# The last expert unit and the last tile's way out in halves of 256 columns

## Chip, cores and metric

The kernel runs on one core of one Trainium2 chip. The metric is the time of one execution on the device in microseconds (us); the median of three runs stands for a kernel. Engines: TensorE (PE in the rows; its weight loads are PEld), VectorE (DVE), ScalarE (ACT), GpSimd (POOL) and SyncE (SP), whose queue issues the DMAs.

## What is computed

One block with linear attention and a mixture of experts over 8 sequences of 1024 tokens, 128 features each. Cut to what matters here:

```python
x = x + ga * attention(layernorm(x) * (1 + ca) + sa)
h = layernorm(x) * (1 + cb) + sb
scores = sigmoid(h @ gate_w.T + lb_bias); topw, topi = top_k(scores, 2)
for e in range(8):                      # every expert on every token
    y = silu(h @ gw[e].T) * (h @ uw[e].T) @ dw[e].T
    out = out + where(token chose e, y * wmean[e], 0)
out = out + shared_mlp(h)
x = x + gb * out
```

The change touches only the very end of the last two statements: the last expert unit of the last tile, and the way of that tile's sum into the output.

## The kernel before

The attention part fills some 60% of the time at the start and is not touched. The expert part works on 16 tiles of 512 tokens (two per batch row `b`; TILES = 16). Two experts of width 64 make one unit of 128 hidden features, the shared network is the fifth (`SH` = 4), so there are UPR = 10 units per row and 80 in all. The first two units of a row are the shared ones of its two tiles, then come four for the first tile and four for the second. A text that speaks of unit n means the n-th of the 80; unit 79 is the last one. `expert_row` exists once per engine and is called for row 0, in a loop for rows 1 to 6, and once more for row 7.

Every float32 product is made of three matmuls on parts: high weights by high data, low weights by high data, high weights by low data. For one unit:

- TensorE, `gate_up` (lines 706 to 720, matmuls in lines 702 to 704): three 512-column matmuls into a gate bank (`ps_t` or `ps_a`) and three into an up bank (`ps_q` or `ps_i`), three units ahead.
- ScalarE, `silu` (line 943), from the gate bank.
- VectorE, `masked_up` (line 1270): multiplies the up bank by the choice mask; `hidden` (line 1278): the product with silu's output, into `hid`.
- ScalarE, `hidden_hi` (line 948): rounds `hid` to the 32-bit matmul type, into `hid_hi`.
- GpSimd, `hidden_lo` (line 497): `hid_lo` = `hid` - `hid_hi`.
- TensorE, `down` (lines 729, 730 and 732): two matmuls on `hid_hi`, then, once the low part is there (`lo_done`), the one on `hid_lo`, all added up in `ps_o[0]` (`ps_s`) or `ps_o[1]` (`ps_c[0]`).

`hid`, `hid_hi` and `hid_lo` have two buffers each; a unit waits for the down matmuls of the unit two before it (`down_done`).

When a tile's five units are summed up, ScalarE scales the bank by `gb_row` into `o_sb` (`out`, line 955), TensorE transposes it in four blocks of 128 into `ps_x`, which is `ps_c[1]` (`back`, line 740), VectorE adds it to `x_all` (`finish`, line 1285), and SyncE stores the tile, 256 KB (`store_out`, line 344). Each engine runs its instructions in the order in which they are written; between engines there are only semaphore waits. In the last row, VectorE has `finish` for tile 14 behind unit 78 and ahead of unit 79, and `finish` for tile 15 at the very end. GpSimd runs row 0 in straight code and rows 1 to 7 in a loop. SyncE ends by waiting until all stores have landed (line 380).

Of the kernel before, what the change touches and what calls it, by code (L numbers as in the profile page):

```python
# [13 lines left out]
P = 128  # L14
# [21 lines left out]
def adaln_block(nc, x_in, wq, bq, wk, bk, wv, bv, wo, bo, gate_w, lb_bias, eg_w, eu_w, ed_w,  # L36
# [10 lines left out]
    with ExitStack() as ctx:  # L47
# [63 lines left out]
        def sa(name, shape, dt=F32):  # L111
# [93 lines left out]
            gbT_ps gb_done logits_exp router sel_done selT_ps selT_done tot_ps wm_done dwhi_done dwlo_done  # L205
            g_done u_done silu_done mask_done hid_done hi_done lo_done down_done osb_done gbrow_done back_done fin_done""".split()
        s = {n: sem(n) for n in names}
# [24 lines left out]
        SH = UNITS - 1  # L232
        UPR = 2 * UNITS

        PARTS = (0, NCH - CPB, NCH)
# [49 lines left out]
        def _(sp):  # L285
# [83 lines left out]
            for b in range(B):  # L369
# [5 lines left out]
                if b < B - 1:  # L375
                    spread_mask(2 * b + 3)
            store_out(TILES - 1)
            for half in range(2):
                sp.wait_ge(h2_stored[half], 32 * B)
            sp.wait_ge(out_stored, 16 * TILES)  # L380


        @block.gpsimd
        def _(pool):
# [115 lines left out]
            for i in range(UPR):  # L500
                hidden_lo(i, i)
            with pool.Fori(1, B) as b:
                for i in range(UPR):
                    hidden_lo(b * UPR + i, i)


        @block.tensor
        def _(pe):
# [213 lines left out]
            def down(n, u, out_no, ob, j, first, last_):  # L722
# [4 lines left out]
                if first:  # L727
# [5 lines left out]
                   skip_group_check=True).then_inc(s["down_done"], 1)  # L733

            def back(out_no, ob):

                pe.wait_ge(s["osb_done"], out_no + 1)
                wait_count(pe, "fin_done", out_no)
                for j in range(4):
                    last = nc.tensor.transpose(ps_x[:, ts(j, P)], o_sb[:, ob, ts(j, P)], ident[:])  # L740
                last.then_inc(s["back_done"], 1)
# [14 lines left out]
            def expert_row(b, first_row, last_row):  # L756
                for i in range(UPR):
                    n = b * UPR + i
                    t, u = unit(i)
                    if first_row and i == 2:  # L760
                        pe.wait_ge(s["dwhi_done"], 1)
                        pe.wait_ge(s["dwlo_done"], 1)
                    down(n, u, b * 2 + t, t, i, u == SH, u == SH - 1)
                    if first_row and i == 0:
# [21 lines left out]
            expert_row(B - 1, False, True)  # L786
            back(TILES - 1, 1)


        @block.scalar  # L790
        def _(act):
# [153 lines left out]
            def hidden_hi(n, j):  # L945
                act.wait_ge(s["hid_done"], n + 1)
                wait_count(act, "down_done", n - 1)
                A(hid_hi[:, j % 2, :], hid[:, j % 2, :], ACT.Copy).then_inc(s["hi_done"], 1)  # L948

            def out(out_no, ob, downs, gb):  # L950

                act.wait_ge(s["down_done"], downs)

                wait_count(act, "back_done", out_no if ob == 1 else out_no - 1)
                A(o_sb[:, ob, :], ps_o[ob][:], ACT.Identity, scale=gb)\
                    .then_inc(s["osb_done"], 1)
# [11 lines left out]
            def expert_row(b, first_row, last_row):  # L968
                for i in range(UPR):
# [4 lines left out]
                    if first_row and i == 2:  # L974
                        act.wait_ge(s["wm_done"], 1)
                        A(dw_hi[:, 0:SH, :], dw[:, 0:SH, :], ACT.Copy).then_inc(s["dwhi_done"], 1)
                    hidden_hi(n, i)
                    if first_row and i == 0:
# [15 lines left out]
            expert_row(B - 1, False, True)  # L994
            out(TILES - 1, 1, UPR * B, gb_row[:])


        @block.vector
        def _(dve):
# [274 lines left out]
            def hidden(n, j):  # L1274
# [4 lines left out]
                    .then_inc(s["hid_done"], 1)  # L1279

            def finish(tile):

                dve.wait_ge(s["back_done"], tile + 1)
                xs = x_all[:, bass.ds(tile * 512, 512)]
                V.tensor_tensor(xs, xs, ps_x[:], ALU.add).then_inc(s["fin_done"], 1)
# [24 lines left out]
            def expert_row(b, first_row, last_row):  # L1310
                for i in range(2 if first_row else 0, UPR):
                    n = b * UPR + i
                    masked_up(b, i)
                    hidden(n, i)
# [4 lines left out]
                    if i == 2 and not first_row:  # L1319
                        finish(b * 2 - 1)  # L1320
                    if i == 8:
                        finish(b * 2)
# [4 lines left out]
            expert_row(B - 1, False, True)  # L1327
            finish(TILES - 1)

# [28 lines left out]
```

## Time and profile before

| what | value |
|---|---|
| median of three runs | 506.48 us (506.12 to 508.31) |
| the profiled execution's own time | 505.79 us |
| its span, first to last instruction | 504.1 us |
| TensorE busy | 95% of the span |
| VectorE / ScalarE / GpSimd busy | 83% / 63% / 68% |
| mean granted TensorE clock | 0.976 of full speed |

The profile is one execution. Its span is 1.69 us shorter than its time. TensorE is busy nearly everywhere, except in the last fortieth of the span, where its share falls to a half. Rows of a timeline have, in this order: start in us, duration in us, engine, line of the kernel, operation, output and input by their names, and shapes, with an engine's idle time before it and its releaser in brackets. A matmul's end is modelled.

### The profile page before, as it was taken

What the parts mean: (1) busy time and instruction counts of PE and PEld (TensorE: products, weight loads), DVE (VectorE), ACT (ScalarE), POOL (GpSimd) and SP (SyncE); (2) the same over time, 40 slices, a digit from 0 to 9 for tenths busy, and PEclk for the clock granted to TensorE, in tenths of its full rate; (3) what the DMA queues carried; (4) which work ended last, traced back from release to release, by engine and by line L of the source; (5) the groups of instructions that cost most, each with busy time, mean ns of one, the idle gap of its engine ahead of it and who ended that gap; (6) DMA issues with size and microseconds to landing.
All of it is one profiled execution on the core that took longest, in us unless ns stands there. A gap on an engine that the chain in (4) does not pass through costs nothing.

```text
span 504.1 us, 10266 instructions
## 1 busy us (share of the span) xinstructions
PE 480.9 (95%) x2451; PEld 361.4 (72%) x2454; DVE 419.4 (83%) x1080; ACT 319.3 (63%) x918; POOL 345.0 (68%) x430
## 2 busy tenths in 40 slices
PE   7899999999999999999999977899999999999995
PEld 3567777777777777777777753568888888888883
DVE  7699999999999999999999996875666657565573
ACT  3356777777777777777777655355565565555553
POOL 3687888787887887887878845256655656566653
PEclk9899999999999999999999985999999999999998
DMA  4083101100110111011101102413233332422311
GB/s 137 1 244 88 42 2 42 44 19 27 43 43 3 42 44 44 1 44 44 42 2 44 42 3 80 98 42 64 64 84 74 69 87 62 83 61 65 76 49 42
DMA packets 34340, 27.49 MB, mean 55 GB/s; under 512 B 3547, under 2 KB 30070, under 8 KB 34294
## 3 DMA queue, kind: packets, MB, share of 16 engines
q1 hardware_dynamic: 34294, 26.97, 19.5%
q8 instruction: 18, 0.29, 0.3%
q14 instruction: 28, 0.23, 0.1%
HBM read 14.24 MB, written 4.33 MB: 37 GB/s over the span
## 4 chain that ended last, share of the span: by engine, by line
POOL 43%; PE 33%; issue 21%; DVE 1%; ACT 1%; POOLq 1%; DVEq 0%
POOL kv L428 24%; POOL rstd L409 7%; POOL lo_w L448 5%; PE ps_c L732 2%; PE ps_s L732 2%; PE ps_t L702 2%; PE ps_t L703 2%; PE ps_t L704 2%; PE ps_q L703 2%; PE ps_q L704 2%; PE ps_a L703 2%; PE ps_q L702 2%; PE ps_a L702 2%; PE ps_a L704 2%; PE ps_c L729 2%
## 5 line engine op out<-in xcount | busy, mean ns | idle before, releaser
L497 POOL TENSOR_TENSOR hid_lo<-hid,hid_hi 128x512 fp32r<-128x512 f32 x80 | 103.4, 1293 | 82.5 <-ACT hid_hi L948 79.6
L578 PE MATMUL ps_c<-kv,tri 128*128 128x384 f32 (+1 forms) x384 | 127.2, 451 | 0.0
L428 POOL TENSOR_TENSOR kv<-qk,v_aug 128x1024 f32<-128x1024 f32 x64 | 126.1, 1970 | 1.5 <-DVE qk L1035 1.5
L1043 DVE TENSOR_TENSOR prod<-ps_c,qk 128x384 f32<-128x384 f32 x192 | 98.3, 539 | 0.0
L1086 DVE TENSOR_REDUCE red<-prod 128x144 f32<-128x1152 f32 x64 | 85.0, 1328 | 0.0
L578 PEld LDWEIGHTS ps_c<-kv,tri 128*128 128x128 f32 x384 | 63.6, 191 | 29.6 <-issue 10.5
L948 ACT ACTIVATE hid_hi<-hid 128x512 fp32r<-128x512 f32 x80 | 50.1, 627 | 6.8 <-DVE hid L1278 5.5
L539 PE MATMUL ps_a<-w_qkv,hT 128*128 128x384 f32 x128 | 52.4, 492 | 0.0
L943 ACT ACTIVATE silu_g<-ps_t 128x512 f32<-128x512 f32 x40 | 23.9, 597 | 41.4 <-PE ps_t L704 41.4
L828 ACT ACTIVATE xn<-x_all,nmr,rstd 128x128 f32<-128x128 f32 x64 | 31.6, 493 | 20.0 <-POOL nmr L414 20.0
L839 ACT ACTIVATE v_aug<-ps_a 128x128 f32<-128x128 f32 x64 | 24.9, 389 | 24.9 <-PE ps_a L539 24.7
L1270 DVE SCALAR_TENSOR_TENSOR ps_q<-mask,ps_q 128x512 f32<-128x512 bf16 x32 | 22.3, 696 | 20.3 <-PE ps_q L704 20.2
L943 ACT ACTIVATE silu_g<-ps_a 128x512 f32<-128x512 f32 x40 | 23.9, 598 | 23.2 <-PE ps_a L704 22.5
L440 POOL TENSOR_TENSOR s_bd<-s_full,head_mask 128x144 f32<-128x144 f32 x56 | 27.4, 490 | 14.7 <-ACT s_full L876 14.7
L1278 DVE TENSOR_TENSOR hid<-silu_g,ps_i 128x512 f32<-128x512 f32 x40 | 27.4, 685 | 11.1 <-POOL hid_lo L497 8.7
L403 POOL TENSOR_TENSOR ve<-agg,eps 128x4 f32<-128x4 f32 (+1 forms) x36 | 7.9, 219 | 41.3 <-DVE agg L1019 41.3
L409 POOL TENSOR_TENSOR rstd<-ve,half_m 128x4 f32<-128x4 f32 (+1 forms) x36 | 33.8, 939 | 2.8
L876 ACT ACTIVATE s_full<-ps_s 128x144 f32<-128x144 f32 x56 | 16.2, 290 | 29.6 <-PE ps_s L588 29.6
L813 ACT ACTIVATE xn<-x_all,nmr,rstd 128x128 f32<-128x128 f32 x64 | 31.5, 492 | 5.5 <-POOL nmr L414 5.5
L890 ACT ACTIVATE hT<-ps_t,mod 128x128 f32<-128x128 f32 x64 | 29.3, 457 | 5.4 <-PE ps_t L623 4.5
L868 ACT ACTIVATE h2T_w<-ps_t,mod 128x128 f32<-128x128 f32 x64 | 30.2, 472 | 2.4 <-PE ps_t L566 2.1
L448 POOL TENSOR_TENSOR lo_w<-h2T_w,hi_w 128x128 fp32r<-128x128 f32 x64 | 29.2, 457 | 3.5 <-ACT hi_w L870 3.2
(216 smaller groups left out, 1299.9 us busy)
## 6 DMA issues: line engine op xcount, KB each, us to landing
mask<-choices SPq DMA_DIRECT2D x32, 256.0 KB, 5.6
x_all<-in_L_attn_x_dram SPq DMA_DIRECT2D x8, 512.0 KB, 6.6
h_hi<-hi_w SPq DMA_DIRECT2D x16, 256.0 KB, 2.3
h_lo<-lo_w SPq DMA_DIRECT2D x16, 256.0 KB, 2.4
out_dram<-x_all SPq DMA_DIRECT2D x16, 256.0 KB, 2.3
wmod_sb<-in_L_wmod_dram SPq DMA_DIRECT2D x1, 384.0 KB
gl<-L_ffn_expert_gate_w_dram SPq DMA_DIRECT2D x4, 64.0 KB, 2.9
gl<-n_L_ffn_expert_up_w_dram SPq DMA_DIRECT2D x4, 64.0 KB, 2.0
```

The lines of the kernel that those rows point to most:

```text
L409: nc.gpsimd.tensor_tensor(rstd[:, par, lo:hi], ve[:, lo:hi], half_m[:, lo:hi], ALU.pow)\
L428: nc.gpsimd.tensor_tensor(kv[:, c2 % 2, :].rearrange("p (m h d) -> p m h d", h=HEADS, m=HD), k_b.broadcast_to(shape), v_b.broadcast_to(shape),
L448: nc.gpsimd.tensor_tensor(lo_w[:, c8, :], h2T_w[:, c8 % 2, :], hi_w[:, c8, :].bitcast(F32), ALU.subtract).then_inc(s["h2w_free"], 1)
L497: nc.gpsimd.tensor_tensor(hid_lo[:, j % 2, :], hid[:, j % 2, :], hid_hi[:, j % 2, :].bitcast(F32), ALU.subtract).then_inc(s["lo_done"], 1)
L539: mm(ps_a[:, 0:3 * P], hT[:, c1 % 2, :], w_qkv[:], start=False, stop=True)\
L578: last = mm(ps_c[k][:, 0:w], tri[:], kv[:, c3 % 2, k * BANKW:k * BANKW + w], start=True, stop=True)
L813: A(xn[:, c % 2, :], x_all[:, ts(a, P)], ACT.Identity, bias=nmr[:, par, col:col + 1], scale=rstd[:, par, col:col + 1]).then_inc(s["xn_done ...
L828: A(xn2[:, j, :], x_all[:, bass.ds((2 * b * CPB + 2 * (c - 7)) * (P // 2), P)], ACT.Identity, bias=nmr[:, par, 2 + j:3 + j], scale=rstd[:, ...
L943: A(silu_g[:, j % 2, :], ps_g[j % 2][:], ACT.Silu).then_inc(s["silu_done"], 1)
L948: A(hid_hi[:, j % 2, :], hid[:, j % 2, :], ACT.Copy).then_inc(s["hi_done"], 1)
L1043: V.tensor_tensor(prod[:, cols].rearrange("p (m x) -> p m x", x=P), ps_c[k][:, 0:BANKW].rearrange("p (m x) -> p m x", x=P), qk[:, c3 % 4, ...
L1086: V.tensor_reduce(red[:], prod[:].rearrange("p (r d) -> p r d", d=HD), AX_X, ALU.add)\
```

## The change

Unit 79 and tile 15 are handled by functions of their own, in two halves of 256 columns:

- TensorE: `last_down` waits per half for `hid_hi` and makes four matmuls on it (two per half), then waits per half for VectorE's low part (`last_lo`) and makes two more. `last_back` transposes two blocks per half, the first half into `ps_x`, the second into `ps_g[0]` (`ps_t`), each as soon as its half is copied.
- ScalarE: `last_hi` and `last_out` are the rounding and the scaled copy in two instructions each.
- VectorE: `last_hidden` has masking and product in halves and then makes the low part as well, in halves. `finish` of tile 14 comes only after it. `last_finish` adds tile 15 in two halves.
- GpSimd: no low part for unit 79. Its loop covers rows 1 to 6, and the nine low parts of the last row are written out.
- SyncE: the last tile is stored in two DMAs of 128 KB, each behind its own half of the addition.

```diff
+        LAST = UPR * B - 1
@@ block.sync
-            store_out(TILES - 1)
+            for half in range(2):
+                sp.wait_ge(s["fin_done"], TILES + half)
+                sp.dma_start(out_rows[B - 1, 1][:, 2 * half:2 * half + 2],
+                             x_all[:, ts(2 * (TILES - 1) + half, 256)].rearrange("p (c d) -> p c d", d=D))\
+                    .then_inc(out_stored, 16)
...
@@ block.gpsimd
-            with pool.Fori(1, B) as b:
+            with pool.Fori(1, B - 1) as b:
                 for i in range(UPR):
                     hidden_lo(b * UPR + i, i)
+            for i in range(UPR - 1):
+                hidden_lo((B - 1) * UPR + i, i)
@@ block.tensor
+            def last_down():
+
+                for half in range(2):
+                    pe.wait_ge(s["hi_done"], LAST + 1 + half)
+                    cols = ts(half, 256)
+                    mm(ps_o[1][:, cols], dw_hi[:, SH - 1, :], hid_hi[:, LAST % 2, cols], start=False, stop=False,
+                       skip_group_check=True)
+                    mm(ps_o[1][:, cols], dw_lo[:, SH - 1, :], hid_hi[:, LAST % 2, cols], start=False, stop=False,
+                       skip_group_check=True)
+                for half in range(2):
+                    cols = ts(half, 256)
+                    pe.wait_ge(s["last_lo"], half + 1)
+                    last = mm(ps_o[1][:, cols], dw_hi[:, SH - 1, :], hid_lo[:, LAST % 2, cols], start=False, stop=True,
+                              skip_group_check=True)
+                last.then_inc(s["down_done"], 1)
+
+            def last_back():
+
+                pe.wait_ge(s["fin_done"], TILES - 1)
+                for half in range(2):
+                    pe.wait_ge(s["osb_done"], TILES + half)
+                    for j in range(2 * half, 2 * half + 2):
+                        last = nc.tensor.transpose((ps_x, ps_g[0])[half][:, ts(j, P)], o_sb[:, 1, ts(j, P)],
+                                                   ident[:])
+                    last.then_inc(s["back_done"], 1)
+
...
-                    down(n, u, b * 2 + t, t, i, u == SH, u == SH - 1)
+                    if last_row and i == UPR - 1:
+                        last_down()
+                    else:
+                        down(n, u, b * 2 + t, t, i, u == SH, u == SH - 1)
...
-            back(TILES - 1, 1)
+            last_back()
@@ block.scalar
+            def last_hi():
+                act.wait_ge(s["down_done"], LAST - 1)
+                for half in range(2):
+                    act.wait_ge(s["hid_done"], LAST + 1 + half)
+                    A(hid_hi[:, LAST % 2, ts(half, 256)], hid[:, LAST % 2, ts(half, 256)], ACT.Copy)\
+                        .then_inc(s["hi_done"], 1)
+
+            def last_out(gb):
+                act.wait_ge(s["back_done"], TILES - 1)
+                act.wait_ge(s["down_done"], LAST + 1)
+                for half in range(2):
+                    A(o_sb[:, 1, ts(half, 256)], ps_o[1][:, ts(half, 256)], ACT.Identity, scale=gb)\
+                        .then_inc(s["osb_done"], 1)
+
...
@@ block.vector
+            def last_hidden():
+
+                halves = [ts(half, 256) for half in range(2)]
+                up = ps_u[LAST % 2]
+                dve.wait_ge(s["u_done"], LAST + 1)
+                for half, cols in enumerate(halves):
+                    V.scalar_tensor_tensor(out=up[:, cols], in0=mask[:, 1, SH - 1, cols], scalar=1.0,
+                                           in1=up[:, cols], op0=ALU.add, op1=ALU.mult).then_inc(s["mask_done"], 1)
+                dve.wait_ge(s["silu_done"], LAST + 1)
+                dve.wait_ge(s["lo_done"], LAST - 1)
+                for half, cols in enumerate(halves):
+                    dve.wait_ge(s["mask_done"], TILES * SH + half)
+                    V.tensor_tensor(hid[:, LAST % 2, cols], silu_g[:, LAST % 2, cols], up[:, cols], ALU.mult)\
+                        .then_inc(s["hid_done"], 1)
+                dve.wait_ge(s["down_done"], LAST - 1)
+                for half, cols in enumerate(halves):
+                    dve.wait_ge(s["hi_done"], LAST + 1 + half)
+                    V.tensor_tensor(hid_lo[:, LAST % 2, cols], hid[:, LAST % 2, cols],
+                                    hid_hi[:, LAST % 2, cols].bitcast(F32), ALU.subtract).then_inc(s["last_lo"], 1)
+
+            def last_finish():
+
+                for half in range(2):
+                    dve.wait_ge(s["back_done"], TILES + half)
+                    xs = x_all[:, ts(2 * (TILES - 1) + half, 256)]
+                    V.tensor_tensor(xs, xs, (ps_x, ps_g[0])[half][:, ts(half, 256)], ALU.add).then_inc(s["fin_done"], 1)
...
+                    if last_row and i == UPR - 1:
+                        last_hidden()
+                        finish(TILES - 2)
+                        break
...
-                    if i == 8:
+                    if i == 8 and not last_row:
                         finish(b * 2)
```

## Rows read from the trace of the kernel before

**Rows 1.** The page's first line.
```profile
span 504.1 us, 10266 instructions
```

**Rows 2.** Chain of waits, in order of time: start us, us, what.
```profile
481.05 0.44 PE ps_c L740 x4
...
497.26 1.28 POOL hid_lo L497
...
499.13 0.70 ACT o_sb L955
499.87 0.67 PE ps_c L740 x4
500.56 0.69 DVE x_all L1285
```

**Rows 3.** Timeline of all engines, 493.6 to 497.6 us.
```profile
493.64 0.39 PE L704 MATMUL ps_i<-h_lo,uw_hi 128*128 128x512 f32 x1
...
494.51 0.69 DVE L1285 TENSOR_TENSOR x_all<-x_all,ps_c 128x512 f32<-128x512 f32 x1 [1.11 <-PE ps_c L740]
...
494.57 1.29 POOL L497 TENSOR_TENSOR hid_lo<-hid,hid_hi 128x512 fp32r<-128x512 f32 x1 [0.22 <-ACT hid_hi L948]
494.78 0.39 PE L732 MATMUL ps_c<-hid_lo,dw_hi 128*128 128x512 f32 x1
...
495.11 0.69 DVE L1270 SCALAR_TENSOR_TENSOR ps_i<-mask,ps_i 128x512 f32<-128x512 bf16 x1
...
495.84 0.69 DVE L1278 TENSOR_TENSOR hid<-silu_g,ps_i 128x512 f32<-128x512 f32 x1
...
495.91 0.50 PE L732 MATMUL ps_c<-hid_lo,dw_hi 128*128 128x512 f32 x1 [0.28 <-POOL hid_lo L497]
496.56 0.63 ACT L948 ACTIVATE hid_hi<-hid 128x512 fp32r<-128x512 f32 x1 [2.06 <-DVE hid L1278]
...
497.24 0.49 PE L729 MATMUL ps_c<-hid_hi,dw_hi 128*128 128x512 f32 x1 [0.82 <-ACT hid_hi L948]
...
497.57 0.39 PE L730 MATMUL ps_c<-hid_hi,dw_lo 128*128 128x512 f32 x1
```

**Rows 4.** Groups by line and shape: count, busy us, mean ns of one, idle before.
```profile
L1035 DVE SCALAR_TENSOR_TENSOR qk<-e_qk,ps_a 128x256 f32<-128x256 f32 x64 | 26.1, 407 | 3.0 <-ACT e_qk L842 2.8
...
L931 ACT ACTIVATE kv<-ps_c 128x512 f32<-128x512 f32 x1 | 0.6, 594 | 0.0
...
L923 ACT ACTIVATE kv<-ps_c 128x256 f32<-128x256 f32 x1 | 0.4, 372 | 0.0
```

**Rows 5.** Timeline, two ScalarE instructions in a row at 492 us.
```profile
491.78 0.68 ACT L955 ACTIVATE o_sb<-ps_s,gb_row 128x512 f32<-128x512 f32 x1
...
492.35 0.63 ACT L948 ACTIVATE hid_hi<-hid 128x512 fp32r<-128x512 f32 x1
```

**Rows 6.** DMAs: issue durations, timeline, landing times; last stretch's DMA share and GB/s.
```profile
L344 SPq DMA_DIRECT2D out_dram<-x_all x3: 373/377/378, 482.2 to 501.3; - x3
...
474.18 1.24 SPq L287 DMA_DIRECT2D mask<-choices  x2
...
mask<-choices SPq DMA_DIRECT2D x32, 256.0 KB, 5.6
...
out_dram<-x_all SPq DMA_DIRECT2D x16, 256.0 KB, 2.3
...
502.00:504.10 2.10, 0.50 0.44 125
```

**Rows 7.** Timeline where the last row begins, TensorE and GpSimd.
```profile
478.81 0.40 PE L729 MATMUL ps_s<-hid_hi,dw_hi 128*128 128x512 f32 x1
...
480.24 1.29 POOL L497 TENSOR_TENSOR hid_lo<-hid,hid_hi 128x512 fp32r<-128x512 f32 x1 [1.45 <-ACT hid_hi L948]
...
481.79 0.39 PE L732 MATMUL ps_c<-hid_lo,dw_hi 128*128 128x512 f32 x1
```

More of the change, by code:

```diff
@@ L205, in adaln_block @@
             gbT_ps gb_done logits_exp router sel_done selT_ps selT_done tot_ps wm_done dwhi_done dwlo_done
-            g_done u_done silu_done mask_done hid_done hi_done lo_done down_done osb_done gbrow_done back_done fin_done""".split()
+            g_done u_done silu_done mask_done hid_done hi_done lo_done down_done last_lo osb_done gbrow_done back_done fin_done""".split()
         s = {n: sem(n) for n in names}
@@ L376, in _ @@
                     spread_mask(2 * b + 3)
-            store_out(TILES - 1)
+            for half in range(2):
[3 more added lines that the diff above has]
+                    .then_inc(out_stored, 16)
             for half in range(2):
                 sp.wait_ge(h2_stored[half], 32 * B)
-            sp.wait_ge(out_stored, 16 * TILES)
+            sp.wait_ge(out_stored, 16 * (TILES + 1))
         @block.gpsimd
@@ L976, in expert_row @@
                         A(dw_hi[:, 0:SH, :], dw[:, 0:SH, :], ACT.Copy).then_inc(s["dwhi_done"], 1)
-                    hidden_hi(n, i)
+                    if last_row and i == UPR - 1:
+                        last_hi()
+                    else:
+                        hidden_hi(n, i)
                     if first_row and i == 0:
@@ L994, in _ @@
             expert_row(B - 1, False, True)
-            out(TILES - 1, 1, UPR * B, gb_row[:])
+            last_out(gb_row[:])
         @block.vector
@@ L1312, in expert_row @@
                     n = b * UPR + i
+                    if last_row and i == UPR - 1:
+                        last_hidden()
+                        finish(TILES - 2)
+                        break
                     masked_up(b, i)
@@ L1327, in _ @@
             expert_row(B - 1, False, True)
-            finish(TILES - 1)
+            last_finish()
 _INS = ['L0_attn_x', 'L0_attn_Wq', 'L0_attn_bq', 'L0_attn_Wk', 'L0_attn_bk', 'L0_attn_Wv', 'L0_attn_bv',
```

## The prediction

> **What bounds the kernel now.** I read the page's span first [rows 1], then the end of the chain of waits, then a timeline of all engines over the last 8 us. The chain says that the last 7 us are a single file: VectorE's product, ScalarE's rounding, GpSimd's subtraction, TensorE's last matmul, ScalarE's copy, four transposes, VectorE's addition, the store [rows 2]. Up to the last gate and up matmuls (the third up matmul starts at 493.64 and lasts 0.39 [rows 3]) TensorE runs without a gap, so nothing ahead of 494 can be won or lost by this change as long as no engine is delayed there. I number the ten units of the last row 70 to 79; 79 is the last one.
>
> The reader is to see three things in rows 3. First, the masking of unit 79 (line 1270) could start at 494.07, when its up matmuls end, but starts at 495.11: VectorE stood in the addition of the tile ahead (line 1285), which waited for that tile's transposes until 494.51. Second, TensorE holds unit 78's last matmul until 495.91, because GpSimd's low part of 78 runs from 494.57 to 495.86 [rows 3]. That is not touched by the change. Third, from there every stage waits for the whole of the stage before: ScalarE 496.56, TensorE 497.24, GpSimd 497.26 to 498.54, TensorE right behind it, ScalarE 499.13, TensorE 499.87, VectorE 500.56 to 501.25 [rows 2, 3]. The store is issued at 501.3, lands 2.3 us later, at 503.6 [rows 6], and the span closes at 504.1.
>
> **Durations for 256 columns.** VectorE: an operation of the masking's kind with one PSUM operand on 128x256 takes 0.41 us [rows 4]; the next starts 0.09 before its end, so 0.32 after its start, as the masking at 495.11 starts 0.60 after an addition of 0.69 [rows 3]. ScalarE: a copy from PSUM to 128x256 takes 0.37 [rows 4]; the wide copy with the scale of gb_row takes 0.69 [rows 2], and the next instruction starts 0.57 after its start [rows 5]. A copy without scale takes 0.59 for 512 columns and 0.37 for 256 [rows 4], so 256 columns are worth 0.22. The half of the wide copy lies between 0.37 and 0.69; I take 0.69 - 0.22 = 0.47 for it and 0.57 - 0.22 = 0.35 from start to start. The rounding's half: 0.63 [rows 3] less 0.22, 0.41, and 0.30 apart. TensorE: 512-column matmuls follow each other every 0.23 and each is done 0.39 after its start; 128-column transposes, which load new weights each, follow each other every 0.11 (four in 0.44 [rows 2]). A 256-column matmul is not in this trace in this type; between 0.11 and 0.23 I take 0.12, because 512 columns in 0.23 leave 0.11 for 256 and the transposes show that a weight load fits in 0.11. After a wait the first matmul costs 0.11 more (497.24 to 497.57 is 0.33 [rows 3]). A handover between engines costs 0.03 to 0.06 [rows 2, 3].
>
> The Trainium skill ("TensorE: Matmul & The Clock Gate", Back-to-back issue gap, and LDWEIGHTS) gives N/2.4 + 2.5 ns, so 109 ns for 256 columns, beside 107 ns for loading 128 columns of weights. By it the pace would be 0.11 instead of 0.12 and the sum 0.05 us better; it says nothing of this 32-bit type in halves, so the rows' bounds stay.
>
> **The change, part by part.** Masking: its two halves start at 494.07 and 494.39, since nothing stands ahead of them on VectorE any more. Product: halves at 494.71 (done 495.12) and 495.03 (done 495.44). It waits for the low part of 77, long done. Rounding: it must also wait until unit 77's last matmul has read the buffer: that starts at 494.78 and is done at 495.17 [rows 3]. So halves at 495.21 (done 495.62) and 495.51 (done 495.92). Low part: VectorE instead of GpSimd, so 1.28 [rows 2] becomes two operations of 0.41: 495.66 (done 496.07) and 495.98 (done 496.39).
>
> TensorE now is what comes last: unit 78's last matmul starts at 495.91, so unit 79's four high matmuls start at 496.24, .36, .48 and .60, and the two low ones at 496.72 and 496.84. Their inputs are there at 496.12 and 496.44, so these waits cost nothing. The last is done 0.28 after its start (0.39 less 0.11), at 497.12; before it was 499.09, 0.04 ahead of the copy at 499.13. That is 1.97 us, of which the early masking and the low part on VectorE give all; two more matmuls and smaller pieces cost only TensorE's pace.
>
> Copy: halves at 497.16 (done 497.63) and 497.51 (done 497.98). Transposes: four take 0.67 after the wait [rows 2], two take 0.45: 497.68 to 498.13 and 498.03 to 498.48; they write two different banks, so the second pair doesn't wait for the first addition. Addition: 498.16 (done 498.57) and 498.51 (done 498.92). Before it was done at 501.25: 2.33 us earlier.
>
> Stores: the first half is issued at 498.62. One issue of SyncE lasts 0.38 [rows 6], so the second comes at 499.06 with 0.06 for the wait between them, not at 498.97; at worst 0.62 apart, as two mask loads are (1.24 for both [rows 6]), at 499.24. Against 501.3 this is 2.24 (2.06 to 2.33). From issue to landing the 256 KB store takes 2.3; its data take 0.92 of it (0.44 of the 2.1 us from 502.00 [rows 6]), so 128 KB need 0.46 less if all else stays: 1.84. Between 1.84 and 2.3 I take 2.05, the middle, since half of that stretch may not shrink with the bytes: a gain of 0.25 (0 to 0.46).
>
> For the store, the Trainium skill ("DMA: Bandwidth & Descriptors", the fixed part of some 2 us and bytes / 436 GB/s; its rules for authors say to coalesce small transfers) speaks against splitting. By its rate half the bytes save 0.30 us, and the second issue's fixed part runs beside the first, so the sum would be 0.05 us better than mine, 2.54.
>
> The addition of the tile ahead moves behind the two low parts: 496.30 to 496.99. Its store goes from about 495.2 to 497.04. It lands 2.3 later, at 499.3, and the first half, issued at 498.62, moves its data in the last part of its own time to landing, so the two hardly meet. On SyncE it stands ahead of the last stores and has 1.2 us left. The last transposes wait for this addition too, at 497.68: 0.69 left. If that cover were gone, each tenth beyond would be on the path. GpSimd's last row becomes straight code of nine subtractions; it costs nothing unless the code is late (below).
>
> **The sum.** 2.24 + 0.25 = 2.49 us, bounds by the parts: 0.55 less if a matmul half takes 0.23 (five steps of 0.11), 0.25 less for a slow landing, 0.18 less for the issue; 0.3 more for the best store. So 1.5 to 2.8, with 0.3 each way for handovers and ScalarE's halves. Against the profiled execution's own 505.79 (span 504.1, 1.69 around it) it gives 503.3, span 501.6. The median of the three runs shown, 506.48, lies 0.69 higher, and I forecast for it 504.0.
>
> **Rivals.**
> A. The narrow pieces are dear: half matmuls at 0.2 to 0.23, ScalarE's copy near its full 0.69. For it: no narrow matmul of this type is in the trace. Against: transposes at 0.11. Gain 1.3 to 2.0, 504.5 to 505.2. Chance 13%.
> B. Stores take the place: the second waits behind the first and lands no sooner than 2.3 after an issue at 499.24 or later, gain 2.06 or less, so 504.4 to 504.9. Chance 7%.
> C. The end is cheaper than I take it: landing in 1.84 and issue at 498.97, and transposes of the second half that start with loaded weights. Gain 2.8 to 3.2, 503.3 to 503.7. Chance 15%.
> D. Slower: GpSimd leaves its loop one row sooner and runs the last row as straight code. If that code has to be fetched then, the low part of unit 70 (at 480.24 [rows 7], done 481.53) is late, and TensorE stops. TensorE's matmul on it starts at 481.79 [rows 7], so 0.26 is free. It decides from a stall of about 0.26 + 2.49 = 2.75 us; one as long as the mask loads take from issue to landing, 5.6 [rows 6], gives 506.48 - 2.49 + 5.3 = 509.3. Against it: TensorE leaves its own loop at 478.81 with no idle time [rows 7]. Chance 5%.
> The rest, 60%, is the forecast's case, 503.6 to 504.4.
>
> **How the numbers follow.** A measurement of this kernel can tell about 0.5%, 2.53 us, from no change; my sum lies right at it. The forecast's case I split in half, 30% each side. Faster by over 0.5%: 30 + 15 = 45%. Within: 30 + 13 + 7 = 50%. Slower: 5%. The range reaches from C's lower end to A's upper end and 0.3 for the spread of medians: 503.2 to 505.5; out of it lies D and little more.
>
> **What would show it.** In the changed kernel: the first masking half near 494.07; high matmul halves of unit 79 from 496.24 at about 0.12 apart; no wait of the low matmuls for VectorE; down finished near 497.1; the additions near 498.2 and 498.5; two store issues 0.45 apart and a landing about 2.05 after the second; GpSimd unchanged up to unit 78. Wrong it would be if TensorE waited for last_lo (then VectorE's halves or ScalarE's are dearer), if additions end later than 499.2, or if the span of the part before 493 changed.

## The result, and the profile after

The changed kernel takes 502.36 us (median of 5 runs, 502.24 to 503.65) against 506.48 (505.77 to 508.31, 5 runs); the ratio is 0.9921, 95% interval 0.9898 to 0.9944. That is 4.1 us, where 2.5 were forecast. The profiled execution took 502.24 us, its span is 500.5, against 505.79 and 504.1 [rows 1]: 3.55 us between these two. The medians are 0.57 further apart, since 506.48 lies 0.69 above its profiled execution and 502.36 only 0.12.

Read the tail first. Timeline of the changed kernel, all engines, from the last up matmul on:

```profile
492.58 0.39 PE L711 MATMUL ps_i<-h_lo,uw_hi 128*128 128x512 f32 x1
...
493.01 0.76 DVE L1340 SCALAR_TENSOR_TENSOR ps_i<-mask,ps_i 128x256 f32<-128x256 bf16 x2 [0.68 <-PE ps_i L711]
...
493.68 0.74 DVE L1346 TENSOR_TENSOR hid<-silu_g,ps_i 128x256 f32<-128x256 f32 x2
...
494.19 0.72 ACT L990 ACTIVATE hid_hi<-hid 128x256 fp32r<-128x256 f32 x2 [0.76 <-PE ps_c L739]
494.71 0.76 DVE L1351 TENSOR_TENSOR hid_lo<-hid,hid_hi 128x256 fp32r<-128x256 f32 x2 [0.28 <-ACT hid_hi L990]
...
494.85 0.50 PE L739 MATMUL ps_c<-hid_lo,dw_hi 128*128 128x512 f32 x1 [0.28 <-POOL hid_lo L502]
...
495.19 0.28 PE L747 MATMUL ps_c<-hid_hi,dw_hi 128*128 128x256 f32 x1
...
495.31 0.28 PE L749 MATMUL ps_c<-hid_hi,dw_lo 128*128 128x256 f32 x1
...
495.67 0.39 PE L754 MATMUL ps_c<-hid_lo,dw_hi 128*128 128x256 f32 x2
...
496.16 0.84 ACT L997 ACTIVATE o_sb<-ps_c,gb_row 128x256 f32<-128x256 f32 x2 [1.25 <-PE ps_c L754]
...
496.77 0.41 PE L764 MATMUL ps_c<-ident,o_sb 128*128 128x128 f32 x2 [0.72 <-ACT o_sb L997]
...
497.22 0.42 DVE L1359 TENSOR_TENSOR x_all<-x_all,ps_c 128x256 f32<-128x256 f32 x1 [1.16 <-PE ps_c L764]
497.56 0.41 DVE L1359 TENSOR_TENSOR x_all<-x_all,ps_t 128x256 f32<-128x256 f32 x1
497.67 0.89 SPq L380 DMA_DIRECT2D out_dram<-x_all  x2
```

These rows answer to [rows 3] and [rows 2]. The last up matmul ends at 492.58 + 0.39 = 492.97; before it was 494.03. From there to the end of the span is what I call the tail: 500.5 - 492.97 = 7.53 us, and 504.1 - 494.03 = 10.07 before. So 2.54 us were won in the tail and 1.06 ahead of it. A span is printed to a tenth, so the difference of two such tails is good to 0.1. An execution's own time, printed to a hundredth, less the end of its last up matmul gives 505.79 - 494.03 = 11.76 and 502.24 - 492.97 = 9.27, a gain of 2.49 us; I call this the tail by own time. In the tail TensorE waits for GpSimd's low part of unit 78 until 494.85, then runs six half matmuls without a wait, 0.12 apart; both low halves were there before it reached them (VectorE is done with them at 494.71 + 0.76 = 495.47, TensorE comes to them at 495.67). Groups by line and shape of the changed kernel, and its last stores (mean ns of one; issue durations; KB and us to landing):

```profile
L997 ACT ACTIVATE o_sb<-ps_c,gb_row 128x256 f32<-128x256 f32 x2 | 0.8, 470 | 1.2 <-PE ps_c L754 1.2
L1340 DVE SCALAR_TENSOR_TENSOR ps_i<-mask,ps_i 128x256 f32<-128x256 bf16 x2 | 0.8, 426 | 0.7 <-PE ps_i L711 0.7
...
L990 ACT ACTIVATE hid_hi<-hid 128x256 fp32r<-128x256 f32 x2 | 0.7, 408 | 0.8 <-PE ps_c L739 0.8
...
L380 SPq DMA_DIRECT2D out_dram<-x_all x2: 373/421/469, 497.7 to 498.1; - x2
...
out_dram<-x_all SPq DMA_DIRECT2D x2, 128.0 KB, 1.9
```

Half of the wide copy takes 0.47, a rounding half 0.41, a masking half 0.43, and the half store lands in 1.9 where the whole one took 2.3 [rows 6].

The 1.06 us ahead of the tail arise in the first 20 us. Stretches of 4 us, kernel before and then the changed one (length; busy us and instructions of PE, PEld, DVE, ACT, POOL; granted clock; DMA share; GB/s), each with two projections on TensorE and the second step of attention on VectorE:

```profile
8.00:12.00 4.00, 3.10 (x16) 1.51 (x16) 2.48 (x15) 1.96 (x7) 3.33 (x11) 1.00 0.39 115
...
16.00:20.00 4.00, 3.78 (x12) 1.95 (x13) 2.23 (x6) 1.69 (x6) 2.48 (x4) 0.57 0.00 0
...
16.87 1.49 PE L539 MATMUL ps_a<-w_qkv,hT 128*128 128x384 f32 x2
...
19.06 0.42 DVE L1035 SCALAR_TENSOR_TENSOR qk<-e_qk,ps_a 128x256 f32<-128x256 f32 x1 [1.10 <-ACT e_qk L842]
```

```profile
8.00:12.00 4.00, 3.66 (x14) 1.51 (x14) 2.48 (x15) 1.96 (x7) 3.29 (x11) 0.57 0.40 115
...
16.00:20.00 4.00, 3.39 (x16) 1.95 (x17) 3.22 (x6) 1.79 (x7) 3.48 (x4) 1.00 0.00 0
...
16.55 0.81 PE L546 MATMUL ps_a<-w_qkv,hT 128*128 128x384 f32 x2
...
18.06 0.42 DVE L1088 SCALAR_TENSOR_TENSOR qk<-e_qk,ps_a 128x256 f32<-128x256 f32 x1 [0.30 <-ACT e_qk L878]
```

In these first 20 us both executions have one stretch of 3 to 4 us at half the clock (1.2 instead of 2.4 GHz). In the kernel before it falls on 16 to 20 us, where the projections are awaited: the two shown take 1.49 us instead of 0.81, and the second step of attention comes 1.00 later than in the changed kernel, at 19.06. In the changed one it falls on 9 to 12, and the matmuls on GpSimd's constants at 14.4 wait anyway. The code there is the same in both. Both have a second low stretch near 300 us (299.4 to 316.5 before, 305.5 to 315.8 after), but from the second step of attention to the first masking of the expert part they take 309.15 and 309.13 us, so between these two executions it makes no difference. Two questions follow: are the tail's 2.5 us made as the prediction says, and is the rest chance?

### The profile page after: what moved, and what is told of

Read it like the earlier page. It is cut to its first block, busy times and chain, and to the rows that moved or that the text cites. A ratio compares the mean times of both kernels' runs of the same rounds, so it can differ in the third digit from the quotient of the medians.

```text
span 500.5 us, 10266 instructions
## 1 busy us (share of the span) xinstructions
PE 478.0 (96%) x2454; PEld 360.1 (72%) x2457; DVE 420.3 (84%) x1085; ACT 319.4 (64%) x920; POOL 343.6 (69%) x429
## 4 chain that ended last, share of the span: by engine, by line
POOL 44%; PE 33%; issue 19%; POOLq 1%; DMA 1%; ACT 1%; SPq 0%; DVE 0%; DVEq 0%; ACTq 0%
POOL kv L433 25%; POOL rstd L414 7%; POOL lo_w L453 5%; PE ps_s L739 2%; PE ps_a L709 2%; PE ps_a L710 2%; PE ps_t L709 2%; PE ps_t L710 2%; PE ps_q L710 2%; PE ps_t L711 2%; PE ps_a L711 2%; PE ps_c L739 2%; PE ps_q L711 2%; PE ps_s L736 2%; PE ps_s L737 2%
## 5 line engine op out<-in xcount | busy, mean ns | idle before, releaser
L502 POOL TENSOR_TENSOR hid_lo<-hid,hid_hi 128x512 fp32r<-128x512 f32 x79 | 102.1, 1293 | 81.3 <-ACT hid_hi L984 78.4
L585 PEld LDWEIGHTS ps_c<-kv,tri 128*128 128x128 f32 x384 | 63.6, 191 | 29.6 <-issue 10.5
L1323 DVE SCALAR_TENSOR_TENSOR ps_q<-mask,ps_q 128x512 f32<-128x512 bf16 x32 | 22.3, 696 | 20.3 <-PE ps_q L711 20.2
L445 POOL TENSOR_TENSOR s_bd<-s_full,head_mask 128x144 f32<-128x144 f32 x56 | 27.5, 491 | 14.8 <-ACT s_full L912 14.8
```

Source lines behind the costliest of these rows:

```text
L502: nc.gpsimd.tensor_tensor(hid_lo[:, j % 2, :], hid[:, j % 2, :], hid_hi[:, j % 2, :].bitcast(F32), ALU.subtract).then_inc(s["lo_done"], 1)
L585: last = mm(ps_c[k][:, 0:w], tri[:], kv[:, c3 % 2, k * BANKW:k * BANKW + w], start=True, stop=True)
```

## The experiments

Ratios are to the kernel before in the same comparison. The tail is always the span's end less the end of the last up matmul (start + 0.39); gains by own time stand beside those by spans. A dummy is a matmul on a constant tile whose result nobody reads; both kernels make some in TensorE's idle times, and some experiments add more.

**e1_move**: the kernel before, with the addition of the tile ahead behind unit 79.

```diff
-                    if i == 8:
+                    if i == (9 if last_row else 8):
                         finish(b * 2)
```

> The kernel before with one edit: tile 14's addition comes after unit 79's product on VectorE. Counted from the end of the last up matmul to the end of the span (10.07 us before, 7.53 after the change). Single-file theory: the masking starts at once, 1.04 us sooner, and everything behind it moves with it, so 9.03 us, a gain of 1.04. Rival: the rounding is held by unit 77's last matmul and TensorE by unit 78's low part, so that less than 0.7 arrives at the end (9.4 or more).

Tail 506.2 - 497.22 = 8.98 us, a gain of 1.09 (1.02 by own time); 505.35 us, ratio 0.9967 (0.994 to 0.9993). Single file, as expected.

**e2_lo**: the kernel before, the last low part by VectorE, 512 columns wide.

```diff
-            with pool.Fori(1, B) as b:
+            with pool.Fori(1, B - 1) as b:
...
+            for i in range(UPR - 1):
+                hidden_lo((B - 1) * UPR + i, i)
...
+                    if last_row and i == UPR - 1:
+                        dve.wait_ge(s["hi_done"], n + 1)
...
+                        V.tensor_tensor(hid_lo[:, i % 2, :], hid[:, i % 2, :], hid_hi[:, i % 2, :].bitcast(F32),
+                                        ALU.subtract).then_inc(s["lo_done"], 1)
```

> The kernel before with unit 79's low part made by VectorE at the full 512 columns, GpSimd's last row written out. Single-file theory: 0.69 on VectorE for 1.28 on GpSimd, a gain of 0.6, so 9.45 us from the last up matmul to the end. Rival: VectorE starts later on what ScalarE made than GpSimd did, or runs slower on this type, and the gain is under 0.4.

Tail 502.3 - 492.92 = 9.38, a gain of 0.69 (0.62 by own time); 505.28 us, ratio 0.9973 (0.9949 to 0.9997). By own time the two edits alone give 1.02 + 0.62 of the 2.49; if they add up, 0.85 is left for the halves, the split store among them.

**e3_straight**: the kernel before, only GpSimd's last row written out in ten subtractions (the first edit of e2_lo, with `UPR`).

> The kernel before with GpSimd's last row written out in ten subtractions and nothing else, to see what other code does to the part ahead of the tail. Theory of chance: the 1.06 us that the profiled execution after the change gained ahead of 494 us comes from where the stretch of low granted clock falls in the first 20 us, and that is chance: this kernel's times spread as those of before (505.8 to 508.3), median within 0.7 of before's. Rival: the changed code shifts it in every execution; then this kernel's median is 1 us or more below before's. The tail stays 10.07 in both.

506.4 us, ratio 0.9992 (0.9973 to 1.001), tail 9.98 (11.78 by own time, where the kernel before has 11.76). Straight code on GpSimd costs nothing, which disposes of rival D. Nor does it shift the part ahead in this profile: the first masking comes at 328.33, before at 328.21.

**e4_warm**: the changed kernel with twelve more dummy matmuls at the start.

```diff
-            keep_busy(ps_c[0], 3)
+            keep_busy(ps_c[0], 6)
             pe.wait_ge(s["setup_dve"], 9)
...
-            keep_busy(ps_c[0], 2)
+            keep_busy(ps_c[0], 6)
             pe.wait_ge(s["setup_act"], 3)
...
-            keep_busy(ps_c[0], 3)
+            keep_busy(ps_c[0], 8)
             pe.wait_ge(s["const_all"], 1)
```

> The changed kernel with twelve more dummy matmuls in the idle times of TensorE in the first 15 us (3, 4 and 5 more at three places). If the stretch of low clock there costs the time: no low clock between 5 and 20 us, the last up matmul ends at 493.0 or sooner, median at or below 502.3 and hardly an execution above 502.8, where the changed kernel had two of five at 503.4 and 503.7. Rival: the low stretch is not what costs; then the times spread over 502.2 to 503.7 as before, or the dummies themselves add up to 1 us.

No low clock up to 24 us, but 503.33 us (502.42 to 504.13), ratio 0.9917 (0.9894 to 0.9941), a miss: 502.3 or less was expected. The tail is 7.59, by own time 9.27 as in the changed kernel. In the profiled execution the instruction at 18.06 comes at 18.55. The dummies are not what delays it: the last eight are done at 14.79, and GpSimd's last constant is set from 14.62 to 14.83, 0.49 later than in the changed kernel. The delay begins where VectorE waits for the input, here first in this run and then in the changed kernel:

```profile
7.60 0.48 DVE L1067 BATCH_NORM_STATS2 st<-x_all 128x6 f32<-128x128 f32 x2 [0.41 <-DMA x_all<-in_L_attn_x_dram]
```

```profile
7.21 0.49 DVE L1067 BATCH_NORM_STATS2 st<-x_all 128x6 f32<-128x128 f32 x2
```

So the arrival of the first load is a second cause of differences near the start. This instruction starts between 7.11 and 7.60 in the profiles, and in the five profiles without a low stretch near the start, or with one that is over by 12 us, the second step of attention follows 10.85 to 10.95 after it. Whether the dummies cost the executions that were not profiled something is not shown.

**e5_after**: the changed kernel itself, once more.

> The changed kernel once more, unaltered, beside the kernel before. The tail's gain is 2.54 us by the two profiles (10.07 to 7.53 us from the last up matmul to the end of the span). Theory of chance: the rest of the first comparison's 4.1 us lay in where the low-clock stretch of the first 20 us fell, so over more executions the medians differ by 2.2 to 2.9 us (ratio 0.9943 to 0.9957). Rival: the changed kernel is systematically quicker ahead of the tail too; then its median stays near 502.4 and the ratio at 0.992.

504.43 us (502.55 to 506.3, 12 runs) against 505.98 (27 runs), ratio 0.9967 (0.995 to 0.9985). The medians are 1.55 apart, less than the 2.2 to 2.9 expected, and far from the rival's 4.1. Its tail is again 7.53 (9.27 by own time), but its last up matmul ends at 495.27, 2.3 us later than in the first profile of the same code. The interval doesn't even touch that of the first comparison: with executions 4 us apart, five of them are no measure of 2.5 us.

**e6_nomove**: the changed kernel, the addition of the tile ahead back in its place.

```diff
-                        last_hidden()
                         finish(TILES - 2)
+                        last_hidden()
```

> The changed kernel with tile 14's addition back ahead of unit 79's masking. With halves behind it, I expect the early masking to be worth less than the 1.04 us it was worth alone, since TensorE would be waiting for unit 78's low part anyway: 0.5 us lost, 8.05 us from the last up matmul to the end. Rival, that the parts simply add: 1.04 lost, 8.6.

Tail 503.6 - 495.17 = 8.43: 0.90 lost (0.87 by own time), where I expected 0.5; nearer to the rival. Its timeline:

```profile
497.42 0.72 ACT L990 ACTIVATE hid_hi<-hid 128x256 fp32r<-128x256 f32 x2 [1.79 <-DVE hid L1346]
...
497.89 0.38 PE L747 MATMUL ps_c<-hid_hi,dw_hi 128*128 128x256 f32 x1 [0.34 <-ACT hid_hi L990]
...
498.11 0.28 PE L749 MATMUL ps_c<-hid_hi,dw_lo 128*128 128x256 f32 x1
498.20 0.19 PEld L747 LDWEIGHTS ps_c<-hid_hi,dw_hi 128*128 128x128 f32 x1
498.23 0.36 PE L747 MATMUL ps_c<-hid_hi,dw_hi 128*128 128x256 f32 x1
```

TensorE now waits for the rounding, not for GpSimd, and a weight load behind a wait is no longer hidden: the load for the matmul at 498.23 starts at 498.20, while in the changed kernel that for the one at 495.43 starts at 495.31. From 497.89 on, the high halves start 0.22, 0.12 and 0.20 apart, not 0.12 throughout. I had priced the handovers, not those loads. 504.55 us, ratio 0.9967 (0.9945 to 0.999).

**e7_onestore**: the changed kernel with the last tile stored whole.

```diff
-            for half in range(2):
-                sp.wait_ge(s["fin_done"], TILES + half)
...
+            sp.wait_ge(s["fin_done"], TILES + 1)
+            sp.dma_start(out_rows[B - 1, 1],
+                         x_all[:, ts(TILES - 1, 512)].rearrange("p (c d) -> p c d", d=D)).then_inc(out_stored, 16)
...
```

> The changed kernel with the last tile stored in one DMA of 256 KB behind the second half of the addition. Issue 0.06 us sooner than the second half's, but 2.3 instead of 1.9 us to landing: 0.33 lost, 7.86 us from the last up matmul to the end. Rival: the split store is worth nothing, since the second half's issue waits behind the first: 7.5.

Tail 505.0 - 497.22 = 7.78, so the split store is worth 0.25 (0.29 by own time, 0.33 expected). Its median, 504.21 us, ratio 0.9956 (0.9939 to 0.9973), is even below e5_after's in the same comparison: a quarter of a microsecond can be seen in the tail alone.

**e8_reorder**: unit 79's high matmuls ahead of unit 78's low one.

```diff
             def last_down():
 
+                pe.wait_ge(s["hi_done"], LAST)
+                for w in (dw_hi, dw_lo):
+                    mm(ps_o[1][:], w[:, SH - 2, :], hid_hi[:, 1 - LAST % 2, :], start=False, stop=False,
+                       skip_group_check=True)
                 for half in range(2):
...
+                pe.wait_ge(s["lo_done"], LAST)
+                mm(ps_o[1][:], dw_hi[:, SH - 2, :], hid_lo[:, 1 - LAST % 2, :], start=False, stop=False,
+                   skip_group_check=True).then_inc(s["down_done"], 1)
                 for half in range(2):
                     cols = ts(half, 256)
                     pe.wait_ge(s["last_lo"], half + 1)
...
+                    if last_row and i == UPR - 2:
+                        continue
```

> A version meant to be better: the changed kernel with unit 79's four high matmuls ahead of unit 78's low one, to fill the time in which TensorE waits for GpSimd (494.41 to 494.85 in the changed kernel's profile). The last low matmul then ends 0.25 us sooner, 7.28 us from the last up matmul to the end. Rival: TensorE then waits for VectorE's second low half, or pays the wait's 0.11 three times, and the gain is under 0.1.

503.33 us (502.28 to 503.74), ratio 0.9946 (0.9926 to 0.9966). Tail 501.6 - 494.22 = 7.38, a gain of 0.15 (0.11 by own time), where 0.25 was expected. Its timeline on TensorE:

```profile
495.90 0.38 PE L751 MATMUL ps_c<-hid_hi,dw_hi 128*128 128x256 f32 x1
...
496.13 0.28 PE L753 MATMUL ps_c<-hid_hi,dw_lo 128*128 128x256 f32 x1
496.24 0.35 PE L751 MATMUL ps_c<-hid_hi,dw_hi 128*128 128x256 f32 x1
...
496.55 0.39 PE L756 MATMUL ps_c<-hid_lo,dw_hi 128*128 128x512 f32 x1
```

The wait for GpSimd is gone, but TensorE now waits for the rounding: the high halves start 0.23, 0.11 and 0.19 apart (495.90, 496.13, 496.24, 496.43), as in e6_nomove, so part of the gain is lost again. The median lies 1.10 below e5_after's in the same comparison, ten times what the tail gives.

**e9_before_busy, e10_after_busy, e11_reorder_busy**: the kernel before, the changed one and the reordered one, all with e4_warm's dummies cut to 5, 6 and 6 at its three places, nine more than in the kernel before.

> The kernel before with nine more dummy matmuls (2, 4 and 3 at three places) in TensorE's idle times of the first 15 us, fewer than in the run that held the clock up there. Theory: the low-clock stretch near the start is what spreads the times by 3 us; without it the first masking of the expert part starts near 327.5 as against 327.2 to 331.2 in the profiles so far, times within 505.0 to 506.5, median 505.3, so 1.1 us below the kernel before. Rival: the spread has another cause and stays.

> The changed kernel with the same nine dummy matmuls. With the start held still on both sides, the change alone should be seen: 2.54 us below the kernel before with these dummies (2.3 to 2.8), so a median of 502.8. Rival: if the change did something ahead of 494 us as well, the difference is 3.3 or more.

> The reordered version (unit 79's high matmuls ahead of unit 78's low one) with the same nine dummies: 0.15 us below the changed kernel with them, 502.65, by the profiles' 7.38 against 7.53 us from the last up matmul to the end. Rival: no difference.

505.96 (504.94 to 506.69), 502.61 (502.32 to 503.62) and 503.43 us (502.36 to 503.86); ratios 0.9974 (0.9958 to 0.9991), 0.9908 (0.9885 to 0.9932), 0.9916 (0.9893 to 0.994). The first two profiles show no low clock in the first 24 us, e11_reorder_busy still has one on 17 to 21. The spread of the kernel before shrinks from 3.0 us (505.94 to 508.94 in this comparison) to 1.75: the stretch near the start is probably one cause of it. The median of e9_before_busy lies 0.8 below the kernel before, where 1.1 was expected. Between the first two the medians stand 3.35 apart, above my 2.3 to 2.8 and where the rival had them, though the tails are 10.03 and 7.55 (11.75 and 9.27 by own time). Their profiles speak against the rival all the same: the last up matmuls end 0.22 apart (493.27 and 493.05), and VectorE's first instruction on the input starts 0.26 apart already (7.37 and 7.11). e11_reorder_busy was to be 0.15 below e10_after_busy and is 0.82 above it, while its tail by own time is 0.12 shorter: a miss, and again the medians differ by more than the tails. So a second place had to be looked at: near 300 us, where attention ends and TensorE idles, the clock falls too, in some executions twice.

**e12_before_calm, e13_after_calm, e14_reorder_calm**: the same three with dummies near 300 us as well.

```diff
+                if c == 2:
+                    pe.wait_ge(s["s_read"], 7 * B)
+                    keep_busy(ps_s, 8)
                 if c >= 4:
                     pe.wait_ge(s["whi_done"], 1)
-                    keep_busy(ps_c[0], 3)
+                    keep_busy(ps_c[0], (3, 14, 5, 5)[c - 4])
```

> The kernel before with dummy matmuls in both places where the clock falls: nine in the first 15 us, and 23 more (8, 11, 2 and 2) between 295 and 313 us. Theory: with the clock held at both places the executions agree within about 1 us; median 505.0. Rival: the dummies at 300 us make themselves felt and the median is above 505.5.

> The changed kernel with the same dummies at both places. If all that the change does lies behind 493 us, the median is 2.5 us (2.3 to 2.8) below the kernel before with the same dummies, 502.5. Rival: the changed kernel meets the low clock less often or in a better place for a reason of its own; then the gap shrinks to 2.5 only here, and was 3.35 with the nine dummies alone, or stays above 3 here too.

> The reordered version with the same dummies at both places: 0.15 us below the changed kernel with them by the tails of the profiles (7.38 and 7.39 against 7.53 and 7.55 us). Rival: equal.

505.81 (503.38 to 508.99), 503.8 (500.89 to 504.24) and 503.33 us (500.83 to 503.82); ratios 0.9967 (0.9944 to 0.9989), 0.993 (0.9908 to 0.9951), 0.9912 (0.9887 to 0.9938). The clock wasn't held: all three profiles have a low stretch on 16 to 21 us again, two of them another from 310. e12_before_calm spreads over 5.6 us instead of 1, and its median is 0.8 above the 505.0 expected; e13_after_calm's is 1.3 above its 502.5; e14_reorder_calm is 0.47 below it, where 0.15 was expected. So as a means of calm this failed. It gave three things all the same. The first two medians are 2.0 apart, where 2.3 to 2.8 were expected, and not 3.35, so that number was no constant of the change. The quickest executions of these two, at mean clocks of 0.994 and 0.996, are 503.38 and 500.89, 2.49 apart; that this is the forecast to a hundredth is luck. And e13_after_calm's profile shows what the second place costs. Stretches of 4 us and VectorE's first masking, e13_after_calm and then the changed kernel:

```profile
304.00:308.00 4.00, 2.45 (x11) 0.92 (x9) 3.73 (x7) 1.75 (x5) 2.61 (x6) 1.00 0.00 1
308.00:312.00 4.00, 3.08 (x19) 1.73 (x20) 0.56 (x3) 2.75 (x10) 2.14 (x3) 1.00 0.00 0
...
325.67 0.69 DVE L1326 SCALAR_TENSOR_TENSOR ps_q<-mask,ps_q 128x512 f32<-128x512 bf16 x1
```

```profile
304.00:308.00 4.00, 0.54 (x2) 0.30 (x2) 3.53 (x6) 2.11 (x7) 2.69 (x5) 0.69 0.00 0
308.00:312.00 4.00, 3.36 (x11) 1.67 (x12) 0.23 (x1) 2.35 (x9) 1.76 (x3) 0.50 0.00 0
...
327.19 0.69 DVE L1323 SCALAR_TENSOR_TENSOR ps_q<-mask,ps_q 128x512 f32<-128x512 bf16 x1
```

Although the start was slower (18.31 instead of 18.06), the expert part begins 1.52 us sooner. The changed kernel lacks the added dummies, so the fairer comparison is with the two profiles that have them and a low stretch from 310: from the second step of attention to the first masking e12_before_calm takes 309.87 us, e14_reorder_calm 309.64, e13_after_calm without a low stretch there 307.36. So the low stretch from 310 cost 2.3 to 2.5 us in these two. The span of e13_after_calm is 499.2, the shortest of all.

e12_before_calm's tail is 505.8 - 495.27 = 10.53, 0.46 longer (0.44 by own time) than that of the kernel before. Its stretches (the columns as above) and its last transposes:

```profile
500.00:500.50 0.50, 0.34 (x1) 0.02 (x1) 0.00 (x0) 0.13 (x1) 0.00 (x0) 1.00 0.00 0
500.50:501.00 0.50, 0.00 (x0) 0.00 (x0) 0.00 (x0) 0.50 (x1) 0.00 (x0) 0.78 0.00 0
501.00:501.50 0.50, 0.39 (x2) 0.39 (x3) 0.00 (x0) 0.06 (x1) 0.00 (x0) 0.50 0.00 0
...
501.11 1.11 PE L743 MATMUL ps_c<-ident,o_sb 128*128 128x128 f32 x4 [0.78 <-ACT o_sb L958]
```

The clock fell at about 500.8 and the four transposes took 1.11 us, where they took 0.67 [rows 2]. In the kernel before the clock fell 0.3 us after these transposes; in the changed one 2.6 us after its own. So the old end can run into its own low clock. In such an execution the change would be worth more than my sum has; it was seen in one profile, and how often it happens was not measured.

Where the time ahead of the tail goes, in fourteen profiles, from the low clock's place near the start to the last up matmul, and both forms of the tail (us):

| profile | low clock near the start | second attention step on VectorE | first masking | last up matmul ends | tail | tail by own time |
|---|---|---|---|---|---|---|
| before | 16.1 to 19.5 | 19.06 | 328.21 | 494.03 | 10.07 | 11.76 |
| after | 8.6 to 12 | 18.06 | 327.19 | 492.97 | 7.53 | 9.27 |
| e1_move | 9.5 to 23.2 | 21.55 | 331.23 | 497.22 | 8.98 | 10.74 |
| e2_lo | 8.4 to 11.9 | 18.07 | 327.14 | 492.92 | 9.38 | 11.14 |
| e3_straight | 9.8 to 13.2, 16.7 to 20.1 | 18.91 | 328.33 | 494.32 | 9.98 | 11.78 |
| e5_after | 10.5 to 14, 17.4 to 20.8 | 19.04 | 329.25 | 495.27 | 7.53 | 9.27 |
| e6_nomove | 8 to 14.8 | 18.78 | 329.08 | 495.17 | 8.43 | 10.14 |
| e7_onestore | 9.6 to 23.2 | 21.78 | 331.24 | 497.22 | 7.78 | 9.56 |
| e8_reorder | 9.9 to 13.3, 16.7 to 20.2 | 18.94 | 328.27 | 494.22 | 7.38 | 9.16 |
| e4_warm | none | 18.55 | 327.67 | 493.81 | 7.59 | 9.27 |
| e9_before_busy | none | 18.31 | 327.30 | 493.27 | 10.03 | 11.75 |
| e10_after_busy | none | 18.04 | 327.24 | 493.05 | 7.55 | 9.27 |
| e12_before_calm | 16.1 to 19.5 | 19.36 | 329.23 | 495.27 | 10.53 | 12.20 |
| e13_after_calm | 17.4 to 20.8 | 18.31 | 325.67 | 491.61 | 7.59 | 9.28 |

(e11_reorder_busy and e14_reorder_calm: tails 7.39 and 7.45, by own time 9.15 and 9.16.) By own time, kernels with the same end agree to 0.03, but for e12_before_calm with its slow transposes. From the first masking to the last up matmul every profile needs 165.8 to 166.1 us. All that differs ahead of the tail, 5.6 us, is there by 331 us.

## Why the prediction was right about the tail and wrong about the time

**Masking, product, rounding, low part: right.** From the end of the last up matmul, the first masking half starts 0.04 later (forecast 0.04), the first rounding half 1.22 (1.18), the first low half 1.74 (1.63), the down product is done 3.09 later (3.09).

**TensorE's narrow matmuls: right**, 0.12 apart and 0.28 long, so rival A falls. e6_nomove and e8_reorder show when they are dear: behind a wait, 0.19 to 0.23 apart.

**Copy, transposes, additions: right.** The halves of the copy take 0.47 (0.47), the second addition is done 5.00 after the last up matmul (4.89).

**Stores: right within 0.15.** Issues 0.42 apart (0.44), landing in 1.9 (2.05): a gain of 0.4, or 0.37 by own time, where I took 0.25. By its rate the Trainium skill ("DMA: Bandwidth & Descriptors") gave 0.30. In e7_onestore 0.29 remains of it by own time, since the single store is issued sooner than the second half.

**The sum: right, the last hundredths by luck.** 2.49 forecast; by own time 2.49 in the two profiles and 2.48 between e9_before_busy and e10_after_busy. Two small errors cancel: the second issue comes 5.12 after the last up matmul where 5.03 was forecast (with 7.24 before, 2.12 won instead of 2.24), and the landing wins 0.37 instead of 0.25. By itself the early masking gave 1.02 (1.04 worked out), and taken out of the whole change it costs 0.87.

**The time: wrong.** The median fell 4.1 us, to 502.36, below the forecast range and below rival C. Two steps failed. "Nothing ahead of 494 can be won or lost by this change" is right as to what the code does, but I took it for "nothing will differ": the two profiles of the changed kernel differ there by 2.3 us, executions of the kernel before by up to 4.3 in all (504.92 to 509.24), and the profile that I summed against was one draw of them. The prediction had named a changed span ahead of 493 as a sign of being wrong, and it came, 1.06 us in the profiled pair. And "0.3 for the spread of medians" was far too small: the three runs shown spanned 2.2 us already (506.12 to 508.31), and the range left that out. In the two comparisons in which both kernels ran, the kernel before has a median of 506.09 (32 executions), the changed one 504.23 (17 executions, middle half 502.93 to 504.54): 1.9 between the medians, 2.7 between the lowest (504.92 and 502.24), 2.5 between the means (506.41 and 503.90). The forecast of 504.0 lies 0.23 below the median of those 17 and 1.64 above that of the first five, three of which fell together at 502.24 to 502.36; the profiled one of them has its first low stretch where it costs nothing.

**What stays open.** The 1.06 us of the first pair of profiles are there by 19 us and lie with the low clock, by the projections at 1.49 instead of 0.81; that they are no property of the code is shown by e5_after, the same code 2.3 us later, and by e9_before_busy and e10_after_busy, 0.22 apart with no low clock near the start. Whether the changed kernel gets the better places more often was not settled. The differences of medians, 4.1, 1.55, 3.35 and 2.0 us, average 2.75; with such a scatter that is no evidence of a gain beyond the tail's 2.5, nor against one of a few tenths, such as the transposes at half clock of e12_before_calm would give in some executions.

Of the versions tried, e10_after_busy has the lowest median, 502.61 us, ratio 0.9908, and e13_after_calm and e14_reorder_calm the lowest executions, 500.89 and 500.83. None was timed beside the changed kernel often enough to be set apart from it; by the tails the reordered end is 0.11 better.

## What to carry to other kernels

At the end of a kernel the engines stand in single file, and the sum of a few measured durations forecast this tail to 0.05 us, with single terms up to 0.12 off; halves are cheap there as long as TensorE finds its inputs ready, and dear by a weight load each where it waits. Before you forecast a median, look at how far executions of the same kernel lie apart: a spread of 2 us among three runs isn't an outlier but the size of the error, and a gain of 2.5 us is then to be read in the profiles' tails, from one fixed instruction to the end, not in the medians of five.

## What was unexpected of the hardware

The granted clock of TensorE falls to 1.2 GHz near the start in 13 of the 16 profiles and near 300 us in 15, each time for 3 us or more, up to 14 near the start (e1_move, e7_onestore) and 17 near 300 (299.4 to 316.5 in the kernel before). Before that TensorE had idled between small matmuls (in the kernel before for 1.19 us until 14.40, and the clock fell at 16.1), and the time at which it falls changes from execution to execution of the same code. A low stretch costs nothing where the engines wait for something else (9 to 12 us) and 3.5 us where it lasts from 9.5 to 23 (21.55 against 18.06). The Trainium skill ("TensorE: Matmul & The Clock Gate", What's actually happening) says that the activity is looked at in a window that runs freely and doesn't start with the kernel, so that the point of change varies from run to run. The table agrees as to the point: the first fall comes anywhere from 8 to 17.4 us; what lies behind it no run here shows. The mean granted clock of an execution goes with most of its time: in four comparisons, 9 of the 10 executions of the kernel before at a clock of 0.983 or more took 504.9 to 505.2 us, and all at 0.974 or less took 506.4 or more, up to 509.2.
